# A decoder layer on one core: projections as a stream of steps through the attention units, and transposes of o, x and the rounded tokens by the DMA engines

### Which function is being tuned?

```python
x = x + attn(layernorm(x), wq, bq, wk, bk, wv, bv, wo)     # causal softmax, heads of 64
x = x + fp8(layernorm(x)) @ fp8(ctx_2048) + mask           # one matrix per batch, one scale each for all
xf = layernorm(x).reshape(4096, 1024)
S = softmax(xf @ router_w + router_b)
G, idx = top_k(S.T, 256)                                   # per expert
x = x + scatter_add(idx, G * (xf[idx] @ expert_w + expert_b))
```

### What was edited?

The projections of q, k, v and of the attention's output become groups of eight steps (`tile_groups`), and each attention unit issues its share of the steps (`fill`) between its transposes and the values of the unit before. All use one bank (`M_BANK`). Ahead of the first tile only the first half of batch 0's tokens is projected; the second half of a batch's tokens is projected during its narrow tiles, and the first half of the next batch's during its wide tiles. The units of all tiles and batches run as one ring (`unit`), without the block between batches. The high and low halves of o and of x are made in SBUF (`o_hl`, `xhl`) ahead of the transposes, and DMA transposes issued by SyncE write them to `oT` and `xT`. The rounded tokens of the token loop (`xq`) are transposed by a DMA too, into two buffers. ScalarE writes the high halves of q and k, which VectorE cast before. The token loop does 7 expert steps a turn where it did 6. Of the maxima of the context and expert matrices (`tile_max`), 24 are taken ahead of the first tile and 16 within the first four tiles; the context tiles are spread over all later tiles.

```diff
-EARLY = 6
+EARLY = 7
...
+        def tile_groups(t):
+            b, i = divmod(t, QT)
+            if i >= NARROW and b == B - 1:
+                return [("o", 0, (1, 2, 3)), ("o", 1, (4, 5, 6))]
+            q = 2 * (i % NARROW)
+            if i < 2:
+                plan = [("q", q, (0,)), ("o", 0, (1, 2)), ("o", 1, (3, 4)), ("kv"[i], 1, (5,)), ("q", q + 1, (6, 7))]
+            elif i < QT - 1:
+                plan = [("q", q, (0, 1)), ("o", 0, (2, 3)), ("o", 1, (4, 5)), ("q", q + 1, (6, 7))]
+            else:
+                plan = [("q", q, (0,)), ("o", 0, (1, 2)), ("o", 1, (3,)), ("q", q + 1, (4, 5)), ("k", 0, (6,)), ("v", 0, (7,))]
+            return plan if t else [g for g in plan if g[0] != "o"]
...
+            def transpose_x(m):
+                b, i = divmod(m, QT)
+                sp.wait_ge(x_lo, m + 1)
...
+                for hl in range(2):
+                    sp.dma_start(xT[:, hl, :, i * P:(i + 1) * P], xhl[:, hl, :], transpose=True).then_inc(xT_loaded, 16)
+
+            def transpose_o(t, c):
+                sp.wait_ge(o_lo, 2 * t + c + 1)
+                if t:
+                    sp.wait_ge(wo_done, 2 * t)
+                for hl in range(2):
+                    sp.dma_start(oT[:, hl, 4 * c:4 * c + 4, :], o_hl[:, hl, :], transpose=True).then_inc(oT_loaded, 16)
...
+            for t in range(NT):
+                b, i = divmod(t, QT)
+                if t:
+                    transpose_o(t - 1, 1)
...
+                if t >= 2:
+                    load_x1(t)
+                if b < B - 1:
+                    transpose_x(t)
+                    if t + 1 < (B - 1) * QT:
+                        load_xa(t + 1)
+                transpose_o(t, 0)
+                if t:
+                    store_x1(t - 1)
...
+            def transpose_xq(g):
+                sp.wait_ge(xq_ready, g + 1)
+                if g >= 2:
+                    sp.wait_ge(y_done, g - 1)
+                sp.dma_start(xqT[g % 2][:], xq[:], transpose=True).then_inc(xqT_loaded, 16)
...
             for g in range(NT - 4):
+                turn(g, g % 4, g // 4 + 1)
                 store_x2(g + 1, (g + 1) % 4)
-                turn(g, g % 4, g // 4 + 1)
+                transpose_xq(g + 3)
...
+            def o_step(bank, w, half, d):
                 cols = slice(half * 512, half * 512 + 512)
+                if d % 4 == 0:
+                    pe.wait_ge(oT_loaded, 64 * w + 32 + 8 * d)
+                mm(bank, oT[:, 0, d, :], woT[:, 0, d, cols], start=(d == 0), stop=False)
...
+            def fill(t, p, part, of):
+                steps = share.get((t, p), [])
+                for m, d in steps[part * len(steps) // of:(part + 1) * len(steps) // of]:
+                    kind, n, b, half, arg = groups[m]
+                    bank = ps[:, M_BANK, :]
+                    if d == 0:
+                        if m:
+                            bank_free(m - 1)
+                        if kind != "o" and b:
+                            pe.wait_ge(xT_loaded, 32 * ((b - 1) * QT + (NARROW if half == 0 else QT)))
...
+            def unit(g, p, part, of):
+                t, u = unit_of(g)
+                pe.wait_ge(prob_ready, heads_at(g))
+                if g + 2 <= LAST and not batch_end(g):
+                    unit_scores(g + 2)
+                prob_transposes(g)
+                if batch_end(g) and g % 2:
+                    unit_scores(g + 1)
+                    unit_scores(g + 2)
+                fill(t, p, part, of)
+                if g:
+                    values(g - 1)
...
+            def o_high(t, c):
+                n = 2 * t + c
+                act.wait_ge(o_ready, t * PAIRS + 4 * c + 4)
+                if n:
+                    act.wait_ge(oT_loaded, 32 * n)
+                A(o_hl[:, 0, :], o_sb[:, c * 512:c * 512 + 512], ACT.Copy).then_inc(o_hi, 1)
...
+            def o_low(t, c):
+                n = 2 * t + c
+                dve.wait_ge(o_hi, n + 1)
+                V.tensor_tensor(o_hl[:, 1, :], o_sb[:, c * 512:c * 512 + 512], o_hl[:, 0, :], ALU.subtract).then_inc(o_lo, 1)
```

More of the change, by code:

```diff
@@ new lines, in decoder_layer @@
+        groups = []
+        share = {}
+        ends = {}
+        qk_n = {("k", 0, 0): 0}
+        v_n = {(0, 0): 0}
+        v_prior = {n: min(n, 1) for n in range(PAIRS + 1)}
+        for et in range(PAIRS):
+            qk_n["q", 0, 0, et] = et + 1
+        for t in range(NT):
+            for kind, arg, pairs in tile_groups(t):
+                half = 1 if t % QT < NARROW else 0
+                b = t // QT + 1 - half
+                if kind == "q":
+                    n = qk_n["q", b, half, arg] = len(qk_n)
+                elif kind == "k":
+                    n = qk_n["k", b, half] = len(qk_n)
+                elif kind == "v":
+                    n = v_n[b, half] = len(v_n)
+                else:
+                    n = 2 * (t - 1) + arg
+                if kind in "qk":
+                    v_prior[n] = len(v_n)
+                step = 0
+                for k, p in enumerate(pairs):
+                    take = (8 * (k + 1) + len(pairs) - 1) // len(pairs) - step
+                    share.setdefault((t, p), []).extend((len(groups), d) for d in range(step, step + take))
+                    step += take
+                ends[t * PAIRS + pairs[-1]] = len(groups)
+                groups.append((kind, n, b, half, arg))
@@ L374, in decoder_layer, with batch_end @@
+        def batch_end(g):
+            return g % UNITS >= UNITS - 2 and g < B * UNITS - 2
+        LAST = B * UNITS - 1
+        contexts = {t: [t - NARROW] if t < (B - 1) * QT else
+                    [2 * t - 28, 2 * t - 27] if t < (B - 1) * QT + NARROW else [t] for t in range(NARROW, NT)}
+        MAGS = 24
         final_order = [5, 6, 0, 7, 8, 1, 9, 10, 2, 11, 12, 3, 13, 14, 4] + list(range(15, NT))
@@ L447, in load_we @@
                 sp.dma_start(w_st[:, kt % 4, :], expert_w[kt * P:(kt + 1) * P, :]).then_inc(we_loaded[1], 16)
[L449 to L464, removed]
+            sp.wait_ge(x0T_done, QT)
@@ new lines, in _ @@
+            load_x1(0)
+            load_xa(0)
+            for n in range(MAGS):
+                load_mag(n)
+            for t in range(NT):
+                b, i = divmod(t, QT)
+                if t:
+                    transpose_o(t - 1, 1)
+                if t < NARROW:
+                    per = (NT + DT - MAGS) // NARROW
+                    for n in range(MAGS + t * per, MAGS + (t + 1) * per):
+                        load_mag(n)
+                own = contexts[t] if t >= NARROW else []
+                if b == B - 1 and i == NARROW:
+                    sp.wait_ge(qk_done, len(qk_n))
+                    sp.wait_ge(v_done, len(v_n))
@@ L481, in batch @@
[L481 to L507, removed]
@@ L508, in _ @@
-            batch(B - 1, True)
-            for j in range(2):
-                sp.wait_ge(x1_stored[j], NT // 2 * 16)
+                    load_x1l(2, 2)
+                    load_x1l(3, 3)
+                if b == B - 1 and NARROW < i < QT - 1:
+                    load_we(2 * (i - NARROW) + 2)
+                    load_we(2 * (i - NARROW) + 3)
+                if len(own) > 1:
+                    store_cq(own[0])
+                    load_ctx(own[1])
+                if t + 1 < NT:
+                    load_x1(t + 1) if t == 0 else None
@@ L650, in unit_scores, with prob_transposes @@
                     scores(i, u, slot, 2 * slot)
[L652 to L663, removed]
-                    last.then_inc(pT_done, 1)
-            def prob_transposes(b, i, h, j, banks=None):
-                base = b * CHB + CH0[i] + h * 2
-                for c in range(2):
-                    if banks is not None:
-                        pe.wait_ge(banks[0], banks[1] + c + 1)
-                    else:
-                        pe.wait_ge(pT_lo, base if i == NARROW and h is first else base - 1 + c)
-                    keys, blocks = parts(i, c)
-                    for n, t in enumerate(range(keys.start, keys.stop)):
-                        last = nc.tensor.transpose(psT[:, blocks.start + n, :], prob[:, j, t * P:(t + 1) * P], id_f[:])
+            def prob_transposes(g):
+                t, u = unit_of(g)
+                i = t % QT
+                for c in range(2):
+                    if g:
+                        pe.wait_ge(pT_lo, 2 * g - 1 + c)
+                    if i < NARROW:
+                        for k in range(i + 1):
+                            own = prob[:, g % 2, 512 * c + k * P:512 * c + k * P + P]
+                            last = nc.tensor.transpose(psT[:, 4 * c + k, :], own, id_f[:])
+                    else:
+                        keys, blocks = parts(i, c)
+                        for n, k in enumerate(range(keys.start, keys.stop)):
+                            last = nc.tensor.transpose(psT[:, blocks.start + n, :], prob[:, g % 2, k * P:(k + 1) * P], id_f[:])
                     last.then_inc(pT_done, 1)
@@ L870, in _, with values @@
```

(237 more changed lines are left out.)

798 lines of the change are left out of this document (241 added, 557 removed).

### What does the profiler show before the change?

How to read it: one execution, slowest core, us unless ns; L and a number is a source line. 1 busy time by engine, 2 the same in 40 slices (tenths; PEclk the granted TensorE clock), 3 DMA queues, 4 the chain that set the end, 5 groups by cost and what they waited for, 6 DMA issues and landing times.

```text
span 2463.9 us, 47201 instructions
## 1 busy us (share of the span) xinstructions
PE 2177.1 (88%) x19076; PEld 1363.6 (55%) x19106; DVE 1913.8 (78%) x3827; ACT 1264.4 (51%) x2762; POOL 419.5 (17%) x313
## 2 busy tenths in 40 slices
PE   4794889999889999996989999798989599999998
PEld 3443666665456666545666664465666355555543
DVE  7886788975578888656889965678887899995475
ACT  4213777751277777116777721577775355552111
POOL 0000012202302111141031104321120000001066
PEclk8896999999899999997999999799999799999999
DMA  7262111111101111111011111312102344421095
GB/s 258 78 190 92 27 40 51 46 48 39 56 19 57 40 54 34 56 40 34 28 57 53 32 44 49 110 53 61 40 31 91 128 146 162 138 86 52 1 321 191
DMA packets 58696, 192.96 MB, mean 78 GB/s; under 512 B 7920, under 2 KB 8048, under 8 KB 58480
## 3 DMA queue, kind: packets, MB, share of 16 engines
q1 hardware_dynamic: 58048, 188.39, 23.1%
q10 hardware_dynamic: 432, 1.57, 0.2%
HBM read 130.17 MB, written 59.77 MB: 77 GB/s over the span
## 4 chain that ended last, share of the span: by engine, by line
PE 46%; DVE 33%; issue 6%; ACT 4%; DMA 2%; POOL 1%; POOLq 0%; SPq 0%; DVEq 0%; ACTq 0%
DVE negmax L1425 8%; DVE pT L1441 7%; PE ps L618 4%; PE ps L616 4%; PE ps L617 4%; PE ps L677 4%; PE ps L724 3%; PE ps L726 3%; PE ps L725 3%; PE ps L941 3%; PE ps L943 3%; PE ps L942 3%; PE ps L638 2%; DMA x1l<-x_dram 2%; PE ps L641 2%
## 5 line engine op out<-in xcount | busy, mean ns | idle before, releaser
L1031 ACT ACTIVATE prob<-ps,ebias,sc 128x512 f32<-128x512 f32 (+7 forms) x512 | 425.5, 837 | 40.8 <-DVE ebias L1427 37.8
L1425 DVE TENSOR_REDUCE negmax<-ps 128x1 f32<-128x768 f32 (+7 forms) x384 | 363.0, 945 | 88.6 <-PE ps L641 88.0
L1044 ACT ACTIVATE pT<-ps 128x384 f16<-128x384 f32 (+2 forms) x640 | 303.5, 524 | 178.0 <-PE ps L677 135.6
L1441 DVE TENSOR_TENSOR pT<-ps,pT 128x384 f16<-128x384 f32 (+2 forms) x640 | 350.0, 588 | 12.9 <-ACT pT L1044 11.8
L638 PE MATMUL ps<-k_sb,q_sb 128*128 128x512 f16 (+3 forms) x768 | 257.7, 336 | 35.0 <-DVE q_sb L1405 18.2
L677 PE MATMUL ps<-id_f,prob 128*128 128x128 f32 x1664 | 240.8, 280 | 43.1 <-DVE pT L1441 36.2
L1019 ACT ACTIVATE qt<-ps,bqk,sc 128x512 f32<-128x512 f32 x72 | 56.0, 777 | 407.0 <-PE ps L618 316.6
L641 PE MATMUL ps<-k_sb,q_sb 128*128 128x512 f16 (+3 forms) x768 | 254.5, 336 | 0.0
L685 PE MATMUL ps<-v_sb,pT 128*128 128x64 f16 x2304 | 246.3, 195 | 3.5 <-DVE pT L1441 3.5
L686 PE MATMUL ps<-v_sb,pT 128*128 128x64 f16 x2304 | 245.9, 194 | 0.0
L687 PE MATMUL ps<-v_sb,pT 128*128 128x64 f16 x2304 | 245.9, 194 | 0.0
(11 more groups left out here) (241 smaller groups left out, 4564.0 us busy)
## 6 DMA issues: line engine op xcount, KB each, us to landing
cx<-in_ctx_dram SPq DMA_DIRECT2D x64, 512.0 KB, 3.8
x<-in_x_dram SPq DMA_DIRECT2D x32, 512.0 KB, 3.7
x_dram<-x SPq DMA_DIRECT2D x32, 512.0 KB, 5.2
x1l<-x_dram SPq DMA_DIRECT2D x32, 512.0 KB, 4.4
x_dram<-x1l SPq DMA_DIRECT2D x29, 512.0 KB, 2.9
x2l<-x_dram SPq DMA_DIRECT2D x28, 512.0 KB, 5.2
out_dram<-x2l SPq DMA_DIRECT2D x28, 512.0 KB, 3.7
xa<-in_x_dram SPq DMA_DIRECT2D x21, 512.0 KB, 4.4
```

The lines of the kernel that those rows point to most:

```text
L1031: A(prob[:, slot, 512 * j:512 * j + width], src, ACT.Exp, scale=col(CEXP), bias=ebias[:, slot, j:j + 1], accum_out=rsum[:, ds(u * heads + ...
L1425: V.tensor_reduce(negmax[:, slot, 0:heads], src, AX_X, ALU.max, negate=True).then_inc(max_ready, heads)
L1441: V.tensor_tensor(pT[:, slot, 1, keys, :], psT[:, blocks, :], pT[:, slot, 0, keys, :], ALU.subtract)\
```

### How long did it take before?

| What | Value |
|---|---|
| device time, median of 3 | 2464.09 us |
| the profiled execution, its time and its span | 2465.68 us, 2463.9 us |
| granted TensorE clock, mean | 0.962 of full speed |
| TensorE matmuls busy | 2177.1 us (88%) |
| VectorE busy | 1913.8 us (78%) |
| ScalarE busy | 1264.4 us (51%) |
| GpSimd busy | 419.5 us (17%) |
| casts of q (L1400) and of k (L1383) on VectorE | 73.0 us, 13.5 us |
| chain that ended last | PE 46%, DVE 33%, issue 6%, ACT 4%, DMA 2% |

### What was predicted before the run?

The prediction took TensorE to set the pace: 2096 us of its work, 125 us of idle time that stays and 80 us of other idle time left unfilled sum to about 2300 us, with a range of 2235 to 2420 us.

### Did it help?

The edit saved 5.2% of the run time.

The changed kernel takes 2336.66 us (median of 4 runs, 2335.17 to 2339.06) beside 2464.36 us of the kernel before (median of 4): 0.9484 of the time, with a 95% interval of 0.9467 to 0.95. The profiled execution has a span of 2335.3 us, 128.6 us less than before.

What follows compares the result with a forecast made beforehand.

Steps and rivals of the forecast that it cites:

- TensorE sets the pace where the change acts.: Whole kernel: TensorE busy 2177.1 of 2463.9 us, full in projection blocks between batches, not at a batch's narrow start.
- 2096 us of work.: TensorE's busy time after three sets of transposes leave it: 2177 - 81 = 2096 us.
- The casts that ScalarE took over: 16-bit casts of q (73.0 us) and k (13.5 us) leave VectorE; ScalarE takes them with its idle third.
- The token loop hardly shortens itself; the seventh step only moves work out of the stretch behind it.: Final token loop: VectorE at 24.22 of 25 us; the seventh expert step moves work out of the full stretch behind.
- Idle time.: TensorE idle: 125 us at start, change to token loop, loop and tail; 80 us elsewhere, about half of 160 us filled.
- The way to a slower kernel: SyncE's queue: 32 output projections and 32 token turns each wait 4 us for DMA transposes, about 2556 us; slower 0.12.

### Why was the prediction right in its direction and range, and where it was off?

**The main cause.** The kernel got 127.7 us faster (2464.36 to 2336.66 us) mainly because the projections were spread as a stream of steps among the attention units, with their casts on ScalarE; the DMA transposes pay because of that (39.3 us). In the old order, left as it was, they would have paid next to nothing: with the transposes of o and x, and every wait that they made, taken out of it with no DMA in their place, the kernel took 2460.0 us beside 2465.82 us. In the new order, with the same number of transposes put back on TensorE as plain work, it took 2376.0 us: 86.9 us below the 2462.92 us of the kernel before, and 39.3 us above the changed kernel. The 86.9 us hold the seventh expert step too, which was worth 18.2 us in the changed kernel.

**"TensorE sets the pace where the change acts."** This was wrong for the attention stretches of the old order. TensorE was 92% busy in the tiles between 300 and 525 us (206.96 of 225 us), but VectorE was 90% busy (202.89 us), and the two waited for each other in turn; when the transposes and 54.9 us of waits around them went, three of TensorE's other waits for VectorE grew from 88.6 to 168.8 us together, and the batches shortened by 8.0 us only. Among the stretches that the stream mixes, TensorE alone set the pace only in the projection blocks between the batches. In the new order a wide tile late in the batch has TensorE full (25.00 of 25 us) with VectorE at 21.95, and TensorE's work counts, though not one for one: 56.0 us of it put back made 39.3 us.

**"2096 us of work."** Measured 2098.9 us. That it came so close is partly luck: the same instructions kept TensorE busy for 2085.4 us with the first output projection of two tiles one pair later and for 2110.5 us with six expert steps, at granted clocks of 0.971 and 0.957. The casts that ScalarE took over cost it 100.6 us (80.5 for q and 20.1 for k); it had half of its time idle (51% busy), not a third, and has room still: 1322.3 us of the span.

**"The token loop hardly shortens itself; the seventh step only moves work out of the stretch behind it."** It went from 292.4 to 289.4 us. With six steps the loop took 288.0 us, with VectorE busy for 279.86 of them, and the kernel 2354.9 us: the seventh step is worth 18.2 us (12.8 us of it seen in the loop and behind it), and it is what makes the freed TensorE time count.

**Idle time.** This is the term that was off, and it explains the distance from 2300 to 2336.66 us. Outside the batches the prediction set 125 us, and 99.1 us were measured (53.9 at the start, 20.1 at the change, 25.1 in the loop and behind it). In the batches it set 80 us, half of what it took the idle time there to be, on the ground that each unit has projection matmuls to fill its waits, and 137.3 us were measured (1639.2 less 1501.9): of 186.6 us before, 49.3 went. The two errors partly cancel. The step that failed is that the fill would be ready when TensorE came to it. In the first two tiles of a batch it was not: the fill itself was the output projection, and it waited for its own DMA transpose, 42.9 us in eight places (seven there, one at the end), with the six to twelve matmuls behind a wait at 0.43 us instead of 0.21 us. With that projection one pair later the wait is 3.0 us, the batches' idle time 98.6 us, about half of the 186.6 us, and the kernel takes 2282.73 us.

**The way to a slower kernel** was that 32 output projections and 32 token turns would each wait 4 us for DMA transposes queued behind other DMAs. The wait came, but in eight tiles, and not through other DMAs in the queue: of the 6.10 us of one, the first 1.7 us pass before VectorE begins the low half of o, which takes 0.60 us; then the transpose of the high half takes SyncE 1.20 us to issue, and that of the low half lands 2.49 us after its issue began. In the token loop the transposes have three turns' lead and only the first is waited for (17.6 us, where the old loop waited 14.5 us for the tokens at the same place).

**What stays open.** No run had the stream with real TensorE transposes, with their trips through PSUM, nor the old order with real DMA transposes. So the 86.9 us hold the stream together with whatever those trips would cost in it. No run kept the casts of q and k on VectorE either. In the old order 61.4 of the 73.0 us for q lay ahead of the first scores (13.3 us) and in the three blocks between the batches (48.1 us), where VectorE was busy for 72 to 73 of 125 us. TensorE waited for q from VectorE in four places of the old order, 18.2 us in all; how much of that the casts alone would give back, and what they would cost in the new order, where they fall among the attention units, is not shown.

### What carries over to other kernels?

The busiest engine need not be the one whose work counts: take the suspected work out in a throwaway kernel first, and see whether the time falls or the waits for the next engine grow. Work that fills an engine's gaps has to be ready before the gap comes, so a fill whose operand passes through a DMA is placed by that DMA's issue and landing time; moving the output projection of two tiles a batch one pair of heads later was worth 53.9 us here. When work leaves an engine that does not set the pace of its stage, something has to be moved into the room, as the seventh expert step was (18.2 us).

### What did the runs show of the hardware?

A DMA transpose occupies SyncE longer than most plain transfers. A stretch of SyncE's queue in the kernel after (start us, us of issue, what):

```profile
891.30 2.62 SPq L488 DMA_TRANSPOSE xT<-xhl  x2
893.97 0.57 SPq L475 DMA_DIRECT2D xa<-in_x_dram  x1
894.64 2.98 SPq L496 DMA_TRANSPOSE oT<-o_hl  x2
897.66 0.58 SPq L520 DMA_DIRECT2D x_dram<-x  x1
898.29 0.43 SPq L509 DMA_DIRECT2D wq_dram<-cq  x1
898.76 0.90 SPq L505 DMA_DIRECT2D cx<-in_ctx_dram  x1
```

Two transposes take 2.62 us to issue and a load of 512 KB 0.57 us; another load of 512 KB, a few transfers behind the transposes, takes 0.90 us. The times to landing count from the start of the issue. The 256 KB of a transpose to xT land after 3.2 us, the 256 KB of the rounded context tile, a plain transfer, after 3.4 us in the same kernel and 2.2 us in the kernel before. The Trainium skill says in "Advanced Engine Details and Errata", X-Bar Transpose (TRN2), that transpose DMAs are as fast as regular ones; the 3.4 us agree with that, the 2.2 us do not. In time of the DMA engines the transposes cost more here: SyncE's DMAs took 23.1% of the 16 engines' span for 188.39 MB before and 33.7% for 227.73 MB after. If a MB of plain transfers took the same engine time in both, about 48 us, a MB of transposes took about 90 us; both are estimates from these shares and the two spans.

A kernel with less TensorE work also came out slower: with 336 transposes left out of the old order the granted clock fell from 0.962 to 0.951 and the time rose by 14.7 us. That the one caused the other is not shown.
